# Four layers of cross-attention and gated experts: layer 2's routing weights applied before the down projection, and pieces of the small layers moved in the schedule

**Profiler page.** How to read it: one execution, slowest core, us unless ns; L and a number is a source line. 1 busy time by engine, 2 the same in 40 slices (tenths; PEclk the granted TensorE clock), 3 DMA queues, 4 the chain that set the end, 5 groups by cost and what they waited for, 6 DMA issues and landing times.

```text
span 2495.4 us, 47090 instructions
## 1 busy us (share of the span) xinstructions
PE 2280.1 (91%) x16926; PEld 1428.1 (57%) x16926; DVE 1818.0 (73%) x4358; ACT 1195.9 (48%) x2562; POOL 788.7 (32%) x796
## 2 busy tenths in 40 slices
PE   4899999999999999999999898888888999999997
PEld 2456665666655555555555454555555666666666
DVE  2676776777677777777777667888888887777774
ACT  3575665554333333333333335566666655555452
POOL 5211111103457566565756563111111111111000
PEclk6797998999999999999999999999999999999997
DMA  2452221220011010110100123232223322222210
GB/s 82 132 151 59 68 66 47 68 54 35 1 38 56 22 47 28 42 43 26 68 34 34 52 58 122 67 107 75 67 69 85 78 77 79 78 78 78 66 29 3
DMA packets 55475, 154.07 MB, mean 62 GB/s; under 512 B 12700, under 2 KB 17764, under 8 KB 52684
## 3 DMA queue, kind: packets, MB, share of 16 engines
q1 hardware_dynamic: 55244, 151.06, 21.4%
HBM read 123.76 MB, written 27.06 MB: 60 GB/s over the span
## 4 chain that ended last, share of the span: by engine, by line
PE 69%; DVE 16%; issue 6%; ACT 4%; DMA 2%; POOL 2%; SPq 1%; DVEq 0%; ACTq 0%; POOLq 0%
PE bank L972 9%; PE bank L1021 9%; PE bank L924 7%; PE bank L1000 7%; DVE mxp L1703 6%; PE bank L979 5%; PE bank L794 4%; PE bank L852 4%; PE bank L922 3%; PE bank L818 2%; PE bank L693 2%; PE bank L666 2%; DVE early L1699 2%; PE bank L977 1%; PE bank L1009 1%
## 5 line engine op out<-in xcount | busy, mean ns | idle before, releaser
L1256 ACT ACTIVATE P<-bank 128x400 f32<-128x400 f32 x1304 | 642.7, 504 | 827.1 <-PE bank L979 598.1
L1703 DVE TENSOR_REDUCE mxp<-bank 100x1 f32<-100x482 f32 x1152 | 748.1, 655 | 321.2 <-PE bank L924 172.9
L924 PE MATMUL bank<-KS,qreg 97*128 97x482 bf16 x1152 | 440.9, 383 | 78.1 <-DVE mxp L1703 53.3
L633 POOL TENSOR_TENSOR accP<-accP,P 128x400 f32<-128x400 f32 x352 | 366.4, 1041 | 333.0 <-ACT P L1244 202.7
L979 PE MATMUL bank<-qreg,KS 128*128 128x200 bf16 x2304 | 398.0, 254 | 8.4 <-ACT P L1256 6.6
L979 PEld LDWEIGHTS bank<-qreg,KS 128*128 128x128 bf16 x2304 | 219.9, 101 | 173.0 <-issue 48.9
L1699 DVE CUSTOM_DVE_ANT_0 early<-bank,early 100x482 f32<-100x482 f32 x384 | 247.0, 656 | 92.3 <-PE bank L924 85.5
L1021 PE MATMUL bank<-P,vreg 128*128 128x400 f32 x768 | 313.3, 503 | 0.8 <-ACT P L1244 0.8
L1244 ACT ACTIVATE P<-P 128x400 f32<-128x400 f32 x232 | 124.4, 536 | 383.3 <-DVE P L1728 369.5
L1000 PE MATMUL bank<-P,vreg 128*32 128x300 f32 (+1 forms) x4608 | 278.4, 350 | 3.7 <-ACT P L1256 0.6
L535 POOL TENSOR_TENSOR rstd_S<-rstd_S,half_power 100x1 f32<-100x1 f32 x32 | 17.5, 548 | 660.9 <-DVE rstd_S L1333 660.8
(11 more groups left out here) (237 smaller groups left out, 3491.5 us busy)
## 6 DMA issues: line engine op xcount, KB each, us to landing
KS<-scratch_k SPq DMA_DIRECT2D x288, 90.4 KB
KS<-scratch_odd SPq DMA_DIRECT2D x288, 90.4 KB
ctxT<-in_ctxT SPq DMA_DIRECT2D x31, 768.0 KB, 5.0
scratch_k<-kpreg SPq DMA_DIRECT2D x12, 1084.5 KB, 5.0
scratch_odd<-kpreg SPq DMA_DIRECT2D x12, 1084.5 KB, 5.2
switch_w<-in_swq SPq DMA_DIRECT2D x8, 1280.0 KB, 6.2
switch_w<-in_swv SPq DMA_DIRECT2D x8, 1280.0 KB, 5.5
vreg<-in_ctxN SPq DMA_DIRECT2D x8, 768.0 KB, 4.2
```

Source lines behind the costliest of these rows:

```text
L633: pool.tensor_tensor(dst, dst, src, ALU.add).then_inc(*did("p_added", s, g, c))
L924: mm = pe.matmul(dst, qreg[0:BIAS_ROW + 1, t % 2, own], KS[0:BIAS_ROW + 1, h // 2, cols], start=True, stop=True)
L1256: act.activation(P[0:CW, n, :], bank[c % 2][0:CW, 0:GW], ACT.Exp).then_inc(*did("exp", s, g, c))
L1703: V_.reduce_max(mxp[:, GH * g + i, ch:ch + 1], src, AX).then_inc(*did("max_chunk", t, n))
```

**Old kernel.**

| | before |
|---|---|
| median of 3 runs | 2498.11 us |
| the profiled execution's own time | 2497.6 us |
| its span in the trace | 2495.4 us |
| TensorE matmul busy | 2280.1 us (91%) |
| VectorE busy | 1818.0 us (73%) |
| ScalarE busy | 1195.9 us (48%) |
| GpSimd busy | 788.7 us (32%) |
| chain that ended last, by engine | PE 69%, DVE 16%, issue 6%, ACT 4%, DMA 2%, POOL 2% |
| 1628 to 1688 us (a slot of layer 2) | PE busy 53.08, DVE busy 48.53, granted clock 0.97 |

**Reference program.**

```python
x = x + _L2_xattn_ref(_layernorm(x), ctx, ctx, ...)      # 16 heads of 8
x = x + _L2_ffn_ref(_layernorm(x), gate_w, w1, w3, w2)   # 16 experts, 64 inner values, top 4
x = x + _L3_xattn_ref(_layernorm(x), ctx, ctx, mask_BxSxS2, ...)

def _L2_ffn_ref(...):
    probs = softmax(einsum('th,eh->te', x, gate_w))
    topk_w, topk_idx = top_k(probs, 4)
    topk_w = topk_w / sum(topk_w)
    scores = einsum('tk,tke->te', topk_w, one_hot)
    act = silu(einsum('th,ehi->tei', x, w1)) * einsum('th,ehi->tei', x, w3)
    expert_out = einsum('tei,eih->teh', act, w2)
    return einsum('teh,te->th', expert_out, scores)

# layer 3's attention has a mask (8 x 100 x 1444, int32):
scores = where(mask == 0, -1e9, q @ k.T / sqrt(8))
```

**Modification.** For layer 2 the four down units become one, of eight matmuls over full 128-row tiles (two experts each), summed in one bank. Before them TensorE spreads the routing weights over the rows of the tiles (16 matmuls, 64 columns of weights each, in two units), and VectorE multiplies them onto `hm` and then makes a single addition to x. The layer's last addition comes at step 43. Several pieces of layers 0, 2 and 3 are issued at other steps: the attention's output projection with the norm behind it one step earlier, the first values one step later, layer 0's keys one step later, and the load of a mask 36 steps earlier than before (for the first mask, 12).

```diff
--- before.py
+++ after.py
@@ -83,7 +83,7 @@
 
 def norm_steps(t):
 
-    return (14, 14, 16) if t < 2 else (15, 17, 19)
+    return (14, 14, 16) if t < 2 else (16, 18, 20)
 
 
 def side_at(t):
@@ -92,7 +92,7 @@
 
 
 def value_steps(t):
-    return (24, 25, 26, 27) if t in (2 * B, 2 * B + 1) else (12, 16, 18, 20)
+    return (24, 25, 26, 27) if t in (2 * B, 2 * B + 1) else (13, 16, 18, 20)
 
 
 def value_banks(t):
@@ -117,7 +117,7 @@
 UPS = {0: ((24, 6), (27, 7), (29, 6), (32, 7), (34, 6), (37, 7), (42, 7), (44, 6)),
        2: ((24, 6), (27, 7), (30, 6), (33, 7)),
        3: ((24, 6), (27, 7), (29, 6), (32, 7), (37, 6), (37, 7))}
-DOWNS = {0: ((39, 6), (50, 7)), 2: ((36, 6), (39, 7), (43, 6), (44, 7)), 3: ((43, 6), (43, 7), (46, 6), (46, 7))}
+DOWNS = {0: ((39, 6), (50, 7)), 2: ((41, 6),), 3: ((43, 6), (43, 7), (46, 6), (46, 7))}
 HM = 6
 
 
@@ -134,8 +134,8 @@
         return [(4 * k + 3, [(e, [(2 * e, 0, 128), (2 * e + 1, 0, 128)]) for e in range(4 * k, 4 * k + 4)])
                 for k in (0, 1)]
     if l == 2:
-        return [(2 * k + 1, [(2 * m + s, [(m, 64 * s, 64)]) for m in range(4 * k, 4 * k + 4)])
-                for k in (0, 1) for s in (0, 1)]
+
+        return [(3, [(None, [(m, 0, 128) for m in range(8)])])]
     return [(3 * k + 2, [(2 * m + s, [(3 * m + 2 * s, 0, 128), (3 * m + 1, 64 * s, 64)]) for m in (2 * k, 2 * k + 1)])
             for k in (0, 1) for s in (0, 1)]
 
@@ -435,7 +435,7 @@
                 context(2 * B + 1)
 
             def out_at(t):
-                return key_lane(t) + (39 if layer(t) == 0 else 21)
+                return key_lane(t) + (40 if layer(t) == 0 else 21)
 
             def key_stores():
                 for t in KEYED:
@@ -489,7 +489,7 @@
 
             def masks():
                 for t in range(3 * B, SLOTS):
-                    yield STEPS * (t - 1)
+                    yield STEPS * (t - 2) + 12 if t > 3 * B else STEPS * (t - 1) - 12
                     if t == 3 * B:
                         sp.wait_ge(*full("y1", 2 * B - 1))
                     else:
@@ -539,12 +539,12 @@
                 l = layer(t)
                 for ch in range(NCH):
                     cols = slice(ch * CH, (ch + 1) * CH)
-                    yield (23 if l == 0 else 6) + 2 * ch
+                    yield (24 if l == 0 else 6) + 2 * ch
                     pool.wait_ge(*seen("k_high", t, ch))
                     pool.tensor_tensor(Kf[:, cols], Kf[:, cols], Kp[:, 0, cols], ALU.subtract).then_inc(*did("k_rest", t, ch))
                 for ch in range(NCH):
                     cols = slice(ch * CH, (ch + 1) * CH)
-                    yield (30 if l == 0 else 14) + 2 * ch
+                    yield (31 if l == 0 else 14) + 2 * ch
                     pool.wait_ge(*seen("k_middle", t, ch))
                     ins = pool.tensor_tensor(Kp[:, 2, cols], Kf[:, cols], Kp[:, 1, cols], ALU.subtract)
                     ins.then_inc(*did("k_low", t, ch))
@@ -588,7 +588,7 @@
 
             def ffn(p):
                 l = layer(p)
-                yield 17 if l != 1 else 11
+                yield 16 if l != 1 else 11
                 pool.wait_ge(*seen("ln_var_F", p))
                 power("ln_rstd_F", p, rstd["F"][:, :], 1)
                 if l != 1:
@@ -760,7 +760,7 @@
                 ps = unit(7, "attnT", p)
                 pe.wait_ge(*seen("attn", p))
                 pe.transpose(ps[:, 0:T], attn[:, :], ident[0:T, 0:T]).then_inc(*filled("attnT", p))
-                yield 14
+                yield 13
                 ps = unit(7, "y", p)
                 pe.wait_ge(*empty("attnT", p))
                 pe.matmul(ps[0:T, 0:D], attnT[:, :], w["wo", l][:, :], start=True, stop=True).then_inc(*filled("y", p))
@@ -778,6 +778,18 @@
                     pe.matmul(ps[0:T, 0:8], before[0:T, 0:T], msk[:, 0:8], start=True, stop=False)
                     pe.matmul(ps[0:T, 0:8], ones[0:T, 0:T], acnt[:, :], start=False, stop=True).then_inc(*filled("position", p))
 
+            def weights_over_rows(p):
+
+                for k in (0, 1):
+                    yield 36 + 2 * k
+                    ps = unit(6 + k, "row_weights", p, k)
+                    pe.wait_ge(*seen("comb", p))
+                    for e in range(8 * k, 8 * k + 8):
+                        r, m = 64 * (e % 2), e // 2
+                        mm = pe.matmul(ps[r:r + 64, (m % 4) * T:(m % 4 + 1) * T], comb[:, e:e + 1].to_broadcast([T, 64]),
+                                       ident[0:T, 0:T], start=True, stop=True, skip_group_check=True)
+                    mm.then_inc(*filled("row_weights", p, k))
+
             def experts(p):
                 l = layer(p)
                 downs = down_units(l)
@@ -785,7 +797,8 @@
                 pe.wait_ge(*seen(f"moe_in{l}"))
                 pe.wait_ge(*empty("xnT", "F", p))
                 for at, what, i in pieces(l, 0, 0):
-                    yield at
+                    if what == "up" or l != 2:
+                        yield at
                     if what == "up":
                         ps = unit(UPS[l][i][1], "up", p, i)
                         for n, wn in ((0, "wa"), (1, "wb")):
@@ -810,9 +823,12 @@
                                     if n == 1 and rows == 64:
                                         mm.then_inc(*filled("down", p, i + s))
                     elif l != 3:
+                        if l == 2:
+                            yield from weights_over_rows(p)
+                            yield at
                         last, outs = downs[i]
                         ps = unit(DOWNS[l][i][1], "down", p, i)
-                        pe.wait_ge(*seen("hidden", p, last))
+                        pe.wait_ge(*(seen("scaled", p, last) if l == 2 else seen("hidden", p, last)))
                         for n, (e, parts) in enumerate(outs):
                             for q, (m, r, rows) in enumerate(parts):
                                 mm = pe.matmul(ps[0:T, n * D:(n + 1) * D], hm[r:r + rows, (m // 2) % HM, (m % 2) * T:(m % 2 + 1) * T],
@@ -1124,13 +1140,13 @@
                     act.activation(ktmp[0:96, 0:CH], ktmp[0:96, 0:CH], ACT.Exp, scale=-0.5).then_inc(*did("k_rms", t))
                     for ch in range(NCH):
                         cols = slice(ch * CH, (ch + 1) * CH)
-                        yield 22 + 2 * ch
+                        yield 23 + 2 * ch
                         if ch == 0:
                             act.wait_ge(*seen("k_normed", t, NCH - 1))
                         act.activation(Kp[:, 0, cols], Kf[:, cols], ACT.Copy).then_inc(*did("k_high", t, ch))
                 for ch in range(NCH):
                     cols = slice(ch * CH, (ch + 1) * CH)
-                    yield (29 if l == 0 else 13) + 2 * ch
+                    yield (30 if l == 0 else 13) + 2 * ch
                     act.wait_ge(*seen("k_rest", t, ch))
                     act.activation(Kp[:, 1, cols], Kf[:, cols], ACT.Copy).then_inc(*did("k_middle", t, ch))
 
@@ -1498,15 +1514,15 @@
                 dve.wait_ge(*seen("heads_taken", p))
                 V_.tensor_tensor(attn[:, :].rearrange("t (h d) -> t h d", h=H), attn[:, :].rearrange("t (h d) -> t h d", h=H),
                                  w["bv", l][0:T, :].rearrange("t (h d) -> t h d", h=H)[:, :, 0:DH], ALU.add).then_inc(*did("attn", p))
-                yield 15
+                yield 14
                 dve.wait_ge(*full("y", p))
                 V_.tensor_tensor(yb[:, :], unit_ps("y", p)[0:T, 0:D], w["bo", l][0:T, :], ALU.add).then_inc(*emptied("y", p))
-                yield 15.5
+                yield 14.5
                 dve.wait_ge(*empty("y", p))
                 m = link(V_.tensor_tensor(X, X, yb[:, :], ALU.add), F)
-                yield 16
+                yield 15
                 dve.wait_ge(*m)
-                yield from norm("F", p, X, F, 16, 22)
+                yield from norm("F", p, X, F, 15, 22)
                 if p and layer(p - 1) != 1:
                     dve.wait_ge(*full("up", p - 1, MOE[layer(p - 1)][2] - 1))
                 elif p:
@@ -1568,6 +1584,26 @@
                 X = x[:, elem(p), :]
                 downs = down_units(l)
                 for at, what, i in pieces(l, 3, 2):
+                    if what == "down" and l == 2:
+                        for k in range(4):
+                            yield (37.8, 38, 39, 39.5)[k]
+                            if k % 2 == 0:
+                                dve.wait_ge(*full("row_weights", p, k // 2))
+                            dve.wait_ge(*seen("hidden", p, k))
+                            ins = V_.tensor_tensor(hm[:, k, :], hm[:, k, :],
+                                                   unit_ps("row_weights", p, k // 2)[:, 2 * T * (k % 2):2 * T * (k % 2 + 1)], ALU.mult)
+                            if k % 2:
+                                ins.then_inc(*emptied("row_weights", p, k // 2))
+                                dve.wait_ge(*empty("row_weights", p, k // 2))
```

(9 more changed lines are left out.)

**Effect.** Faster: a run takes 0.69% less time than it did.

The changed kernel takes 2476.35 us (median of 17 runs, 2465.72 to 2490.12), the kernel before 2495.77 us beside it (17 runs, 2481.45 to 2501.49). The ratio is 0.9931, with a 95% interval of 0.9912 to 0.9951: 0.7% faster, 17 us with 12 to 22 as the interval. Runs of either kernel differ by 20 us and more; the granted clock of TensorE differs with them (0.964 in the changed kernel's slowest run, 0.977 in its fastest). The granted clock given for a stretch is its mean.

The account below looks back on a forecast made before the run. Neither engine is full in layer 2, so time goes where TensorE and VectorE wait for each other. Experts 12, masks 11 and layer 0's values 5 sum to 28 us, from 2498 to 2470 us; range 2457 to 2485 us.

Parts of the forecast that it names:

- The experts: Layer 2: VectorE about 31 us and TensorE 2.3 us lighter; a quarter of 48.6 us of maxima waits credited, 12 us.
- The masks: Layer 3: mask loads issued 36 steps earlier have landed, so nearly all of VectorE's 13.8 us of waits goes, 11 us.
- The moved pieces: Layer 0's value projection one step later saves about 5 us of its 12.8 us wait; other moved pieces count as nothing.
- the other moved pieces each trade one step for another, and I count them as nothing: Pieces moved besides layer 0's value projection: each trades one step for another, counted as no gain or loss.
- the new chain has little room and TensorE stops at it: Layer 2, steps 36 to 43: TensorE stops 3 to 4 us a slot, layer 0 pieces collide, 2506 us; slower 0.04.

**Why the prediction was right in its number, and not in its sum.**

The forecast was 2470 us with 2457 to 2485 as the range; the kernel takes 2476.35 us, 17 us less than before by the ratio, where 28 was forecast. The main causes of that outcome, each measured alone against 2494.0 us: VectorE does about 29 us less work in layer 2, among the row maxima that TensorE waits for (with the new experts alone 2468.52 us, 28 less), and the mask loads of layer 3 no longer stop VectorE and TensorE behind it (2478.56 us, 18 less). The pieces moved in the schedule give back a large part: alone they cost 14 us (2506.88), and with the output projection put back to its old step in layer 0 the full change takes 2456.47 us, 20 us less. The total came near because two terms were too small and one had the wrong sign. That the errors offset each other is luck; the direction was not.

**The experts, forecast at 12 us, gave 28, of which 14 are accounted for.** The forecast said that VectorE's chained accumulations into x stand among the row maxima, and credited a quarter of TensorE's waits for these maxima, 48.6 us. The direction and the cause were right. With the new experts alone the eight slots in which they run take 456.2 us instead of 470.1, 14 us less: TensorE's idle time fell by 9.4 us and its busy time by 4.5. With about the same amount of VectorE's work given back two operations at a step, and TensorE's new and lighter work left as it was, the kernel took 2495.73 us, ratio 0.9996 to the one before, and TensorE's idle time in these slots was back at 59.1 us (53.5 before). So most of the gain comes from VectorE's work; a few us from TensorE's would not show in that run.

The size of the credit came from a row that does not measure lost time: the 48.6 us are waits of TensorE's weight loads, which overlap its matmuls. The matmuls themselves waited 33.5 us there for the maxima, and 25.4 with the new experts alone. That is a quarter less, as assumed, but 8 us and not 12; the weight loads' own waits fell only to 43.8 us. At the full clock a slot of layer 2 fell from 57.2 to 55.4 us, 1.8 us for 3.6 us less of VectorE's work. In the kernel before, every second slot had a granted clock of 0.97 and took 1.5 us more; with the experts alone five slots in a row had 1.00. The interval of the experts' gain in whole runs reaches from 22 to 35 us; what of it is beyond the 14 us lies in stretches that the edit does not touch, and I have no cause for it but the clock granted there.

**The masks, forecast at 11 us, gave 18.** The forecast held the mask's load to be on the path, since VectorE stood for it 13.8 us in five waits, and it was: four slots of layer 3 that took 62.3, 64.0, 64.6 and 61.2 us took 60.6, 60.4, 60.3 and 59.4 us, 11.3 us less with the same busy times of VectorE. Another 9.8 us came at the end of the kernel, where the last wait (2.9 us) went and the granted clock was higher (1.00 instead of 0.96 up to 2440 us); the stretches ahead of these slots were 3.3 us longer. The forecast had no term for the clock.

**The moved pieces, forecast at 5 us gained and otherwise nothing, cost 14.** The 5 us were to come from the values: TensorE's value projection waited 12.8 us for a logarithm of ScalarE. That wait is 2.2 us in the changed kernel, but mostly because TensorE now stands at the output projection ahead of it. With the projection at its old step, moving the values took the wait in five slots of layer 0 from 9.9 to 6.6 us, and in all from 12.8 to 8.8 us.

What failed is "the other moved pieces each trade one step for another, and I count them as nothing". The output projection needs the transposed attention, which ScalarE copies out of its bank. In layer 0 ScalarE has two table loads of 1.28 us, a logarithm of 0.66 us and an exponential of 0.61 us in front of that copy. At step 14 TensorE reached the projection after the copy (0.4 us of waits in all); at step 13 it reaches it before and stands for 3.8 us a slot, 19.5 us in all. Before, it was the values that waited for the same logarithm, about 2 us a slot; the projection stands ahead of them, and needs the end of the exponential too, so its wait is longer. The Trainium skill, page "ScalarE: Activation LUTs", section "What ACT_TABLE_LOAD costs", gives about 1283 ns for the load itself, and the trace agrees with 1.28 us; the drain of about 1380 ns that the page adds does not show here, since the logarithm starts 1.29 us after the load does.

In layers 2 and 3 the early step costs too, by another way: GpSimd's power (the norm's reciprocal root) moved with it, and a cast of VectorE then stands beside GpSimd's subtractions and takes 1.94 us on average (14 casts, 1500 to 2440 us) instead of 0.28 us, in exchange for other operations that got shorter. At the full clock a slot of layer 3 takes 61.4 us with it and 60.4 us without; in layer 2, 56.3 and 55.6 us. The times of whole runs (2456.47 us with the projection back in layer 0, 2449.3 us with it back in all three small layers) do not resolve this, the slots do.

**The rival "the new chain has little room and TensorE stops at it" did not come.** The spreading matmuls waited for nothing, and the down matmuls 0.3 us in all.

What stays open: the three parts alone add up to 33 us, and the whole gave 17. The granted clock is part of it. Three of the eight slots with the experts had 0.94 and one 0.97 in the full change's profile and took about 2 us more than the others, so that together they took 466.3 us, only 3.8 less than before, while layer 3 and the end of the kernel took 14.9 less. With the moved pieces alone four of these eight slots had 0.92, and the eight took 17.7 us more than before. No run explains these drops piece by piece. In layer 0, five slots at the full clock would cost about 2 us each more than before even with the projection at its old step (64.7 against 62.8 us). The trace points at the moved keys, since GpSimd's subtractions for them now lie beside three comparisons of VectorE, which take 2.0 us instead of 0.6; keys and values were not run apart.

**What to carry to other kernels.**

Where several engines take their pieces from one common order of issue, a piece moved one step earlier is not a trade of one step: look up what its producer's engine has in front of it at that step, long operations like table loads above all, and move it only if the producer comes first. A wait that vanishes may only have moved to the operation in front, so look at the sum of the two. Read TensorE's waits from its matmuls, since those of its weight loads overlap them. Here, with both engines busy for about 85% of a slot and feeding each other, work taken from the one that the other waits for was worth about half its length. Test a bundle of changes part by part: here one part took back 20 us and the sum still looked like a success.

**What the runs showed of the hardware.**

- With the same busy time of VectorE (48.5 us in a slot), twelve more operations of 349 ns in three blocks of four at steps 43 to 45 gave 2520 us, and in six pairs at steps 41 to 47 2496 us. A block stands for 1.50 us between two row maxima, a pair for 0.73 us, and the longest wait of a TensorE matmul for a maximum was 1.6 and 1.0 us.
- A short wait can go with more time than its own length: two slots of layer 3 in which VectorE waited 2.7 and 3.3 us for a mask had a granted clock of 0.97 and took 3.6 and 4.3 us more than the same slots without the wait, which had 1.00. A slot with a wait of 2.5 us kept 1.00 and took 1.6 us more.
- In layer 0 the kernel before had two slots with a granted clock of 0.82 and 0.81 that took 74.2 and 73.2 us, where a neighbour with 1.00 took 62.8 us for the same number of instructions. The profiles of other kernels with the old projection have none to three such slots; the two with the moved projection have none, but 0.93 to 0.97 in all of the five slots in which it waits. So each such slot is worth about 10 us of a run, and two runs of one kernel can differ by as much.
- Beside two subtractions of GpSimd (2.03 us together) a cast of 100 x 256 values on VectorE is recorded with 2.06 us instead of 0.28 us: the wait stands in the operation's own time and not as idle time before it.
